# Graph layers on one core: row offsets worked out by VectorE, and a second hand-fetched tile taken over whole by ScalarE

## The chip, the cores and the metric

The kernel runs on one core of a Trainium2 chip. The metric is the time of one execution on the device in microseconds (us); lower is better. The comparison is between the kernel before and the kernel with the change below, both on the same inputs. A change of less than about 0.2% can't be told from none here.

## The reference

A graph of 12,500 nodes with 128 features each and 400,000 edges, sorted by destination node, goes through two message-passing layers, each followed by a residual sum and a layer norm:

```python
# layer 0, relational: a message is a row of a table picked by (type, source)
hr = einsum('ni,rio->rno', x, weight)                 # 3 relations
msg = hr[rel_type, src] * norm[:, None]
x = layernorm(x + relu(segment_sum(msg, dst)))
# layer 1: an edge network
msg_in = concat([x[src], x[dst], edge_features])      # 128 + 128 + 64
messages = silu(msg_in @ W1 + b1) @ W2 + b2
agg = segment_sum(messages, dst) / clip(count, 1)
gate, transform = sigmoid(...), tanh(...)             # of [x, agg]
x = layernorm(x + layernorm(gate * x + (1 - gate) * transform) * gamma + beta)
```

What costs time is that every edge needs one row of 512 bytes (128 float32) out of a table in device memory, twice: once out of `hr` (source and relation, pass one) and once out of `hs`, the table x @ W1[0:128] (source, pass two).

## The kernel before

The kernel runs in phases, one after the other: tables (`phase_tables`), pass one over the edges (`phase_relational`, about 108 to 3906 us of the span), the node update (`phase_nodes`), pass two over the edges (`phase_messages`, about 4050 to 7892 us), and the final update (`phase_update`).

Both passes take the 400,000 edges in 391 steps (GROUPS) of 1024 edges, that is 8 tiles of 128 edges (GROUP = 8, P = 128). Eight steps make one body of a hardware loop (STEPS = 8); there are 48 bodies, and the last 7 steps stand unrolled behind them. A step has ring buffers for its gathered rows, `G[s % RING]` with RING = 4.

Who fetches the rows: GpSimd (POOL), with one indirect DMA per tile of 128 rows (L351 in pass one, L766 in pass two). Pass one then lets TensorE sum the rows of a tile by destination with a one-hot matrix that VectorE (DVE) made; VectorE adds the result to `HU`. In pass two TensorE puts the edge part and the destination part into PSUM, VectorE adds the gathered rows to it (`pre`, L948), ScalarE (ACT) applies silu (`A`, L829), and TensorE sums `A` by destination one step later.

Two tiles of each body are not left to GpSimd whole (BY_HAND = 2). They are the last two of the body's last step (s == 7). Their rows are fetched one DMA per row, by SyncE (SP) and by ScalarE's queue, out of row numbers that stand in SBUF: `by_row` loads up to 28 numbers into registers (L99, a TENSOR_LOAD), and for each row issues one DMA at a computed address (L103). SP has the first of the two tiles in both passes. In pass one ScalarE's queue has the second, 64 rows at s == 0 and 64 at s == 4. In pass two ScalarE's queue has only 64 rows of it, in shares of 12, 12, 12, 12, 8, 8 (ACT_SHARES) behind the activations of steps 0 to 5, and GpSimd gathers the other 64 rows with an indirect DMA of its own (`gather_half`, L773), behind the 6 whole tiles of step 7.

In pass one the row number is 3 * source + type; VectorE works it out once, at the start, for all 12,288 rows (L449), while GpSimd starts on its first gather. In pass two the row number is the source number, read from the input.

The waits that matter: GpSimd may gather step g of pass two once `pre` of step g - 4 has been added (`wait_apart(pool, h_added, g + 1, passed)` with a credit of RING), and step g of pass one once VectorE has ended step g - 3. `hand_free` tells that the buffer of hand-fetched rows (`GH`) may be overwritten: after L947 (the addition of the two hand-fetched tiles in pass two). DMAs of SP and ScalarE are issued by their queues in program order; an activation and what its queue issues next overlap.

Of the kernel before, what the change touches and what calls it, by code (L numbers as in the profile page):

```python
# [21 lines left out]
F32 = mybir.dt.float32  # L22
I32 = mybir.dt.int32
RMAX = bass.bass_isa.ReduceOp.max

P = 128
NODES = 12500
EDGES = 400000
D = 128
# [9 lines left out]
SP_SHARES = (28, 28, 24, 24, 24)  # L39
ACT_SHARES = (12, 12, 12, 12, 8, 8)  # L40
ACT_ROWS = sum(ACT_SHARES)
HALF = 4
# [10 lines left out]
CHUNKS = BLOCKS // CH  # L53
UW = D + 1
BANK = 512
CREDIT = P


def ds(i, n=1):
    return bass.ds(i, n)  # L60
# [20 lines left out]

def tiles_of(i, s, by_hand_too=0):

    if by_hand(i, s):
        return GROUP - BY_HAND + by_hand_too
    return LAST_TILES if is_last(i, s) else GROUP


def landed(i, s, by_hand_too=0):


    per_body = STEPS // RING * GROUP - (BY_HAND - by_hand_too if s % RING == RING - 1 else 0)
    return 16 * (per_body * i + GROUP * (s // RING) + tiles_of(i, s, by_hand_too))


def by_row(nc, eng, engine, table, idx, rows, to, done):


    _, picked = nc.values_load_multi_w_load_instructions(  # L99
        idx, engines=[engine], min_val=0, max_val=table.shape[0] - 1,  # L100
        skip_runtime_bounds_check_because="the rows of the table bound the inputs' node numbers")
    for r, row in zip(rows, picked):
        eng.dma_start(to[r:r + 1, :], table[ds(row), :]).then_inc(done[r % len(done)], 16)  # L103

# [190 lines left out]

def phase_relational(nc, keep, meta, wts, hand, hr, update_weights):

# [4 lines left out]
    with ExitStack() as stack:  # L302
# [10 lines left out]
        GH = b.sb("GH", [P, BY_HAND * P])  # L313
        hand_src, hand_typ = (b.sb(f"hand_{n}", [1, BY_HAND * BODIES * P], I32) for n in ("src", "typ"))
        hand_idx = hand_src
        acc, acc_x = ps[:, 0:D], ps[:, 512:512 + D]
# [22 lines left out]
        iota_ready = b.sem("r_iota_ready")  # L339
        hand_loaded, hand_ready, hand_free = b.sem("hand_loaded"), b.sem("hand_ready"), b.sem("hand_free")  # L340
        hand_sp = [b.sem(f"hand_sp{i}") for i in range(4)]
        hand_act = [b.sem(f"hand_act{i}") for i in range(4)]
# [22 lines left out]
        @block.sync  # L365
        def _(sp):
            sp.dma_start(hand_src[:, :], hand[0:1, 0:BY_HAND * BODIES * P]).then_inc(hand_loaded, 16)
            sp.dma_start(hand_typ[:, :], hand[1:2, 0:BY_HAND * BODIES * P]).then_inc(hand_loaded, 16)
            for to, of in loads:
                sp.dma_start(to, of).then_inc(weights_loaded, 16)  # L370
            sp.wait_ge(hand_ready, 1)
            with sp.Fori(0, BODIES) as i:
                wait_apart(sp, hand_free, i + 1, passed)
                for r in range(0, P, 16):
                    by_row(nc, sp, mybir.EngineType.SP, hr, hand_idx[0:1, ds(2 * i * P + r, 16)], range(r, r + 16),
                           GH[:, 0:P], hand_sp)

        @block.scalar
        def _(act):
            def load(h, m):  # L380
                act.dma_start(meta_sb[m][:, :, :], meta[ds(h), :, :, :].rearrange("o p a c -> (o p) a c")).then_inc(meta_loaded[m], 16)
                act.dma_start(w_sb[m][:, :], wts[ds(h), :, :].rearrange("o p c -> (o p) c")).then_inc(w_loaded[m], 16)

            load(0, 0)
            act.wait_ge(hand_ready, 1)
            act.wait_ge(folded, 2)
            nc.scalar.activation(keep["w2b"][:, :], fold_ps[:, 0:2 * D], ACT.Copy)
            nc.scalar.activation(keep["b2b"][:, :], fold_ps[:, 2 * D:4 * D], ACT.Copy)
            def step(i, s, g):
                m = s // HALF  # L390
                if s % HALF == 0 and not (i is BODIES and m == 1):
                    act.wait_ge(step_done, RING + 1 + g + 1)
                    load(2 * i + m + 1, 1 - m)
                if s % HALF == 0 and i is not BODIES:
                    if m == 0:
                        wait_apart(act, hand_free, i + 1, passed)
                    for r in range(m * P // 2, (m + 1) * P // 2, 16):
                        by_row(nc, act, mybir.EngineType.Activation, hr, hand_idx[0:1, ds((2 * i + 1) * P + r, 16)],
                               range(r, r + 16), GH[:, P:2 * P], hand_act)

            in_bodies(act, step)

        @block.vector
        def _(dve):
# [18 lines left out]
            def back(g, s):  # L423
# [5 lines left out]
                with dve.If(lo < hi):  # L429
                    with dve.Fori(lo + 1, hi + 1) as k:  # L430
# [276 lines left out]
def phase_messages(nc, keep, meta, edges, dst_row, hand, w1e, hs):  # L707
# [3 lines left out]
    with ExitStack() as stack:  # L711
# [50 lines left out]
        def _(pool):  # L762
# [7 lines left out]

            def gather_half(s):
                col = (s % HALF) * GROUP + GROUP - 1
                nc.gpsimd.indirect_dma_start(  # L773
                    out=GH[0:P - ACT_ROWS, P:2 * P], out_offset=None, in_=hs,
                    in_offset=bass.IndirectOffsetOnAxis(ap=meta_sb[s // HALF][0:P - ACT_ROWS, 0, col:col + 1], axis=0),
                ).then_inc(gathered[s % RING], 16)

            def step(i, s, g):
# [5 lines left out]
                gather(s, tiles_of(i, s))  # L784
                if by_hand(i, s):

                    wait_apart(pool, hand_free, i + 1, passed)
                    gather_half(s)

# [29 lines left out]
        def _(act):  # L819
# [4 lines left out]
            act.sem_inc(silu_done, 2)  # L824
            act.dma_start(hand_rows[1][:, :], hand[0:1, 2 * P - ACT_ROWS:2 * P]).then_inc(hand_loaded[1], 16)
            act.wait_ge(a_ones, 2)
            def step(i, s, g):
                act.wait_ge(h_added, RING + g + 1)
# [3 lines left out]
                if s % HALF == 1 and not (i is BODIES and m == 1):  # L832
                    load(2 * i + m + 1, 1 - m)
                if s < len(ACT_SHARES) and i is not BODIES:
                    if s == 0:
                        wait_apart(act, hand_free, i + 1, passed)
                        wait_apart(act, hand_loaded[1], 16 * (i + 1), passed)
                    first, n = sum(ACT_SHARES[:s]), ACT_SHARES[s]
                    by_row(nc, act, mybir.EngineType.Activation, hs, hand_rows[1][0:1, first:first + n],
                           range(P - ACT_ROWS + first, P - ACT_ROWS + first + n), GH[:, P:2 * P], hand_act)  # L840
                    if s == len(ACT_SHARES) - 1:
                        act.dma_start(hand_rows[1][:, :], hand[0:1, ds((2 * i + 4) * P - ACT_ROWS, ACT_ROWS)]).then_inc(hand_loaded[1], 16)

            in_bodies(act, step)
            act.wait_ge(hand_loaded[1], 16 * (BODIES + 1))

        @block.vector
        def _(dve):
# [59 lines left out]
            def step(i, s, g):  # L908
# [28 lines left out]
                with dve.If(lo < hi):  # L937
                    wait_apart(dve, hx_done, base + hi, passed)
                dve.wait_ge(gathered[s % RING], landed(i, s, 1))
                dve.wait_ge(silu_done, g + 1)  # L940
                n = GE
                if by_hand(i, s):
                    n = GE - BY_HAND * P
                    for part in range(4):
                        dve.wait_ge(hand_sp[part], 4 * P * (i + 1))
                        dve.wait_ge(hand_act[part], 4 * ACT_ROWS * (i + 1))
                    nc.vector.tensor_tensor(pre[s % 2][:, n:GE], h_ps[s % 2][:, n:GE], GH[:, :], ALU.add).then_inc(hand_free, 1)  # L947
# [373 lines left out]
def build_program(nc, x, xT, meta, wts, dst_tiles, dst_row, hand, edges, w0, w1sd, w1e, b1, w2T, b2, wgt_top, wgt_bot,  # L1321
                  bgt, gamma, beta, out):
    hr = nc.dram_tensor("hr", (NPAD * NREL, D), F32).ap()
    hs = nc.dram_tensor("hs", (NPAD, D), F32).ap()
    x1 = nc.dram_tensor("x1", (CHUNKS * P, CH * D), F32).ap()
    x1T = nc.dram_tensor("x1T", (D, NPAD), F32).ap()
    with ExitStack() as stack:
# [20 lines left out]
        phase_tables(nc, keep, xT, w0, dst_tiles, hr)  # L1348
        phase_relational(nc, keep, meta, wts, hand, hr, (w2T, wgt_top, wgt_bot, b2, bgt, gamma, beta))
        keep["Hd"] = b.sb("Hd", [P, BLOCKS * D])  # L1350
        phase_nodes(nc, keep, x, w1sd, b1, x1, x1T, hs)
        phase_messages(nc, keep, meta, edges, dst_row, hand, w1e, hs)
        phase_update(nc, keep, x1, x1T, out)
# [53 lines left out]
```

## Time and profile before

| | |
|---|---|
| median of 3 runs | 8211.13 us (8211.11 to 8214.36) |
| the profiled execution | 8200.35 us, of it a span of 8198.5 us |
| granted TensorE clock, mean over the span | 0.758 |
| busy share of the span | POOL 73%, PE 58%, DVE 47%, ACT 9% |
| gathers of GpSimd | 3029 in pass one, 3029 + 48 in pass two |
| rows fetched by hand | SP 6144 + 6144, ScalarE's queue 6144 + 3072 |

The span runs from the first to the last instruction of the profiled execution. A busy engine works; an idle one waits for a semaphore or for its next instruction. Since GpSimd has the largest share, the first question is what its idle 27% are, and in which phase.

### The profile page before, as it was taken

What the parts mean: (1) busy time and instruction counts of PE and PEld (TensorE: products, weight loads), DVE (VectorE), ACT (ScalarE), POOL (GpSimd) and SP (SyncE); (2) the same over time, 40 slices, a digit from 0 to 9 for tenths busy, and PEclk for the clock granted to TensorE, in tenths of its full rate; (3) what the DMA queues carried; (4) which work ended last, traced back from release to release, by engine and by line L of the source; (5) the groups of instructions that cost most, each with busy time, mean ns of one, the idle gap of its engine ahead of it and who ended that gap; (6) DMA issues with size and microseconds to landing.
All of it is one profiled execution on the core that took longest, in us unless ns stands there. A gap on an engine that the chain in (4) does not pass through costs nothing. (4 is left out here: it accounts for less than half of the span.)

```text
span 8198.5 us, 170260 instructions
## 1 busy us (share of the span) xinstructions
PE 4761.4 (58%) x27732; PEld 4383.5 (53%) x27733; DVE 3817.2 (47%) x8505; ACT 713.1 (9%) x853; POOL 5970.6 (73%) x6188
## 2 busy tenths in 40 slices
PE   5333444444444444444566667677777777777763
PEld 3333343334444444444556666666666777777763
DVE  3333333434444444444544444444444555555569
ACT  1000000000000000000211111111111111111125
POOL 4777777777777777777277777777777777777774
PEclk7566656666666666666888888888888989989886
DMA  4222222222222222222544444444444444444422
GB/s 161 58 58 58 58 58 58 57 58 58 58 58 57 58 58 57 58 57 57 168 139 132 137 135 137 137 133 137 135 137 137 131 140 137 132 140 129 140 92 65
DMA packets 446957, 812.85 MB, mean 99 GB/s; under 512 B 176549, under 2 KB 237014, under 8 KB 443766
## 3 DMA queue, kind: packets, MB, share of 16 engines
q0 software_dynamic: 195392, 398.98, 17.1%
q1 hardware_dynamic: 157846, 342.35, 12.4%
q10 hardware_dynamic: 92450, 60.99, 2.4%
q14 instruction: 1253, 10.26, 0.4%
q8 instruction: 16, 0.26, 0.0%
HBM read 756.81 MB, written 44.96 MB: 98 GB/s over the span
## 5 line engine op out<-in xcount | busy, mean ns | idle before, releaser
L351 POOL DMA_INDIRECT G<-hr,idx x3029 | 2871.0, 948 | 981.6 <-issue 960.1
L766 POOL DMA_INDIRECT mG<-hs,mmeta_sb x3029 | 2858.9, 944 | 950.0 <-issue 912.7
L485 PE MATMUL ps<-G,S 128*128 128x128 f32 x6064 | 1259.6, 392 | 1770.6 <-DMA G<-hr,idx 1311.0
L485 PEld LDWEIGHTS ps<-G,S 128*128 128x128 f32 x6064 | 1184.4, 299 | 1838.6 <-issue 1009.1
L982 PE MATMUL ps<-Hd,ST 128*128 x6256 | 1026.8, 331 | 974.4 <-DVE ST L865 969.7
L982 PEld LDWEIGHTS ps<-Hd,ST 128*128 128x128 f32 x6256 | 941.6, 238 | 1130.1 <-issue 1130.1
L419 DVE TENSOR_SCALAR S<-ps,rel,w_sb 128x128 f32<-128x128 f32 x3128 | 1033.1, 404 | 14.3
L948 DVE TENSOR_TENSOR pre<-ps,mG 128x1024 f32<-128x1024 f32 (+1 forms) x391 | 465.6, 1191 | 1203.3 <-DMA mG<-hs,mmeta_sb 997.1
L988 PE MATMUL ps<-A,mS 128*128 128x129 f32 x6256 | 829.4, 289 | 0.2 <-ACT A L829 0.2
L988 PEld LDWEIGHTS ps<-A,mS 128*128 128x128 f32 x6256 | 805.7, 208 | 0.4 <-ACT A L829 0.4
L976 PE MATMUL ps<-w1e_sb,ea 128*128 128x256 f32 x3128 | 747.4, 382 | 39.1 <-DMA ea<-in_edges 36.4
L829 ACT ACTIVATE A<-pre 128x1024 f32<-128x1024 f32 x391 | 413.6, 1058 | 3370.0 <-DVE pre L948 3337.0
L865 DVE TENSOR_TENSOR ST<-dst_all,ps 128x1024 f32<-128x1024 int32 x391 | 476.4, 1219 | 340.8 <-issue 267.2
L428 DVE TENSOR_TENSOR HU<-HU,ps 128x128 f32 x391 | 111.7, 286 | 1120.4 <-PE ps L485 993.0
L976 PEld LDWEIGHTS ps<-w1e_sb,ea 128*128 128x128 f32 x3128 | 566.5, 191 | 105.5 <-issue 40.6
L485 PE MATMUL ps<-G,S_x 128*128 128x128 f32 x1492 | 349.3, 427 | 381.5 <-DVE S_x L419 381.5
L485 PEld LDWEIGHTS ps<-G,S_x 128*128 128x128 f32 x1492 | 322.1, 327 | 407.1 <-DVE S_x L419 407.1
L861 DVE TENSOR_TENSOR mS<-ps,mrel 128x1024 f32<-128x1024 f32 x391 | 478.9, 1225 | 13.5
L415 DVE TENSOR_SCALAR rel<-dstf,neg_kb 128x8 f32<-128x8 f32 x391 | 100.5, 257 | 652.1 <-issue 652.1
L671 ACT ACT_TABLE_LOAD x7 | 9.0, 1283 | 3798.5 <-PEq L302 3793.2
L419 DVE TENSOR_SCALAR S_x<-ps,rel_x,w_sb 128x128 f32<-128x128 f32 x776 | 256.3, 404 | 3.5
L982 PE MATMUL ps<-Hd,ST_x 128*128 x1552 | 207.7, 292 | 0.0
(121 smaller groups left out, 2841.2 us busy)
## 6 DMA issues: line engine op xcount, KB each, us to landing
dst_all<-in_dst_row SPq DMA_DIRECT2D x391, 512.0 KB
ea<-in_edges SPq DMA_DIRECT2D x391, 256.0 KB
GH<-hr SPq DMA_DIRECT2D x6144, 0.5 KB
GH<-hr ACTq DMA_DIRECT2D x6144, 0.5 KB
mGH<-hs SPq DMA_DIRECT2D x6144, 0.5 KB
mGH<-hs ACTq DMA_DIRECT2D x3072, 0.5 KB
G<-hr,idx POOLq DMA_INDIRECT x3029
mG<-hs,mmeta_sb POOLq DMA_INDIRECT x3029
```

Of the source, the lines that this page charges most:

```text
L351: nc.gpsimd.indirect_dma_start(out=G[s % RING][:, u * P:(u + 1) * P], out_offset=None, in_=hr, in_offset=bass.IndirectOffsetOnAxis(ap=idx[ ...
L419: last = nc.vector.tensor_scalar(out[:, u * P:(u + 1) * P], iota_ps, rel_t[:, u:u + 1], w_sb[m][:, c0 + u:c0 + u + 1], ALU.is_equal, ALU.mult)
L428: nc.vector.tensor_tensor(HU[:, ds(lo * UW, D)], HU[:, ds(lo * UW, D)], acc, ALU.add).then_inc(acc_free, 1)
L485: last = nc.tensor.matmul(out, onehot[:, u * P:(u + 1) * P], rows, start=(u == 0), stop=(u == GROUP - 1))
L766: nc.gpsimd.indirect_dma_start(out=G[s % RING][:, u * P:(u + 1) * P], out_offset=None, in_=hs, in_offset=bass.IndirectOffsetOnAxis(ap=meta ...
L829: nc.scalar.activation(A[s % 2][:, :, 0:D], pre[s % 2][:, :].rearrange("p (u f) -> p u f", u=GROUP), ACT.Silu).then_inc(silu_done, 1)
L861: return nc.vector.tensor_tensor(out[:, :].rearrange("p (u n) -> p u n", u=GROUP), nodes, dsts, ALU.is_equal)
L865: return nc.vector.tensor_tensor(out[:, :], dst_all[s % RING][:, :], node_ps[:, ds(k)].to_broadcast([P, GE]), ALU.is_equal)
L948: nc.vector.tensor_tensor(pre[s % 2][:, 0:n], h_ps[s % 2][:, 0:n], G[s % RING][:, 0:n], ALU.add).then_inc(h_added, 1)
L976: last = nc.tensor.matmul(h_ps[s % 2][:, 2 * v * P:2 * (v + 1) * P], ea[s % RING][:, v * P:(v + 1) * P], w1e_sb[:, :], start=(2 * v * P % ...
L982: last = nc.tensor.matmul(h_ps[s % 2][:, u * P:(u + 1) * P], onehot_T[:, u * P:(u + 1) * P], Hd[:, ds(k * D, D)], start=False, stop=True, ...
L988: last = nc.tensor.matmul(out, onehot[:, u * P:(u + 1) * P], A[s % 2][:, u, :], start=(u == 0), stop=(u == GROUP - 1))
```

## The change

- `by_row` no longer gets row numbers but byte offsets, and sees the table and the buffer as bytes: one row is 512 elements of uint8 at offset `at`, in place of one row of 128 float32 at row number `row`.
- VectorE works the offsets out in pass one's start: after 3 * source + type (now into `hand_typ`) it multiplies that by 512, and multiplies the source numbers by 512 in place, two instructions over 1x12544 int32. SP and ScalarE's queue wait for both (`hand_ready` at 3 in place of 1). SP then stores the source offsets to device memory (`hand_at`), where pass two reads them.
- Pass two: `gather_half` is gone. ScalarE's queue fetches all 128 rows of the second tile, in shares of 20, 16, 16, 16, 16, 16, 16, 12. Share 0 of a body goes out at the end of the body before (once ahead of the loop), share s + 1 behind the activation of step s.

```diff
-ACT_SHARES = (12, 12, 12, 12, 8, 8)
-ACT_ROWS = sum(ACT_SHARES)
+ACT_SHARES = (20, 16, 16, 16, 16, 16, 16, 12)
...
-def by_row(nc, eng, engine, table, idx, rows, to, done):
+def by_row(nc, eng, engine, table, offsets, rows, to, done):
     _, picked = nc.values_load_multi_w_load_instructions(
-        idx, engines=[engine], min_val=0, max_val=table.shape[0] - 1,
+        offsets, engines=[engine], min_val=0, max_val=(table.shape[0] - 1) * ROW_BYTES,
...
-    for r, row in zip(rows, picked):
-        eng.dma_start(to[r:r + 1, :], table[ds(row), :]).then_inc(done[r % len(done)], 16)
+    flat = table.rearrange("n f -> (n f)").bitcast(U8).rearrange("(o b) -> o b", o=1)
+    for r, at in zip(rows, picked):
+        eng.dma_start(to[r:r + 1, :].bitcast(U8), flat[:, ds(at, ROW_BYTES)]).then_inc(done[r % len(done)], 16)
...
-            sp.wait_ge(hand_ready, 1)
+            sp.wait_ge(hand_ready, 3)
+            sp.dma_start(hand_at, hand_src[:, :]).then_inc(hand_stored, 16)
...
             nc.vector.scalar_tensor_tensor(out=hand_idx[:, :], in0=hand_src[:, :], scalar=float(NREL), in1=hand_typ[:, :],
                                            op0=ALU.mult, op1=ALU.add).then_inc(hand_ready, 1)
+            dve.wait_ge(hand_ready, 1)
+            nc.vector.tensor_scalar(hand_idx[:, :], hand_idx[:, :], float(ROW_BYTES), None, ALU.mult).then_inc(hand_ready, 1)
+            nc.vector.tensor_scalar(hand_src[:, :], hand_src[:, :], float(ROW_BYTES), None, ALU.mult).then_inc(hand_ready, 1)
...
                 gather(s, tiles_of(i, s))
-                if by_hand(i, s):
-
-                    wait_apart(pool, hand_free, i + 1, passed)
-                    gather_half(s)
...
+            def take(share, i):
+                if share == 0:
+                    wait_apart(act, hand_free, i + 1, passed)
+                    wait_apart(act, hand_loaded[1], 16 * (i + 1), passed)
+                first, n = sum(ACT_SHARES[:share]), ACT_SHARES[share]
+                by_row(nc, act, mybir.EngineType.Activation, hs, hand_rows[1][0:1, first:first + n], range(first, first + n),
+                       GH[:, P:2 * P], hand_act)
...
-                if s < len(ACT_SHARES) and i is not BODIES:
...
+                if i is not BODIES:
+                    take((s + 1) % STEPS, i + (s + 1) // STEPS)
+                    if s == STEPS - 2:
+                        act.dma_start(hand_rows[1][:, :], hand[0:1, ds((2 * i + 3) * P, P)]).then_inc(hand_loaded[1], 16)
```

GpSimd's instructions of pass two, at the end of a body (step 7, then the loop's branch). Before:

```order
L766 DMA mG<-hs,mmeta_sb 128x128 x8
L109 REGISTER_ALU
L766 DMA mG<-hs,mmeta_sb 128x128 x6
L773 DMA mGH<-hs,mmeta_sb 64x128
L66 REGISTER_ALU
L66 COMPARE_AND_BRANCH
```

With the change:

```order
L774 DMA mG<-hs,mmeta_sb 128x128 x8
L111 REGISTER_ALU
L774 DMA mG<-hs,mmeta_sb 128x128 x6
L67 REGISTER_ALU
L67 COMPARE_AND_BRANCH
```

One gather in 63 is gone; nothing else stands differently.

ScalarE's instructions of pass two at step 5 (an ISA row ahead of a DMA works out its address; `mhand_rows` holds the row numbers or offsets). Before, with the first of the share's eight rows:

```order
L828 REGISTER_ALU
L829 ACTIVATE A<-pre 128x8x128
L821 ISA
L821 DMA mmeta_sb<-in_meta 128x96
L99 TENSOR_LOAD mhand_rows
L103 ISA
L103 DMA mGH<-hs 1x128
```

With the change, step 5 and then step 6:

```order
L835 REGISTER_ALU
L836 ACTIVATE A<-pre 128x8x128
L818 ISA
L818 DMA mmeta_sb<-in_meta 128x96
L100 TENSOR_LOAD mhand_rows
L105 DMA mGH<-hs 1x512 x16
L835 REGISTER_ALU
L836 ACTIVATE A<-pre 128x8x128
L100 TENSOR_LOAD mhand_rows
L105 DMA mGH<-hs 1x512 x12
L844 ISA
L844 DMA mhand_rows<-hand_at 1x128
```

The address row ahead of each row's DMA is gone, and each share is longer; steps 6 and 7, which had no share, now have one.

VectorE's instructions at the start of pass one, ahead of its first step. Before:

```order
L410 CAST dstf<-meta_sb 128x32
L449 SCALAR_TENSOR_TENSOR hand_src<-hand_src,hand_typ 1x12288
L452 COPY b_all<-b_sb 128x128
L66 UNCONDITIONAL_BRANCH
L66 ISA
```

With the change:

```order
L415 CAST dstf<-meta_sb 128x32
L454 SCALAR_TENSOR_TENSOR hand_typ<-hand_src,hand_typ 1x12544
L457 TENSOR_SCALAR hand_typ<-hand_typ 1x12544
L458 TENSOR_SCALAR hand_src<-hand_src 1x12544
L460 COPY b_all<-b_sb 128x128
L67 UNCONDITIONAL_BRANCH
```

Two long instructions on one partition now stand between the first one and VectorE's first step.

## Rows read from the trace of the kernel before

**Rows 1.** The page: busy time, share and count by engine.

```profile
PE 4761.4 (58%) x27732; PEld 4383.5 (53%) x27733; DVE 3817.2 (47%) x8505; ACT 713.1 (9%) x853; POOL 5970.6 (73%) x6188
```

**Rows 2.** Groups on POOL: count, busy us, mean ns, idle before, releasers.

```profile
L351 POOL DMA_INDIRECT G<-hr,idx x3029 | 2871.0, 948 | 981.6 <-issue 960.1 <-DVEq L467 19.4 <-DVE idx L408 2.1
L766 POOL DMA_INDIRECT mG<-hs,mmeta_sb x3029 | 2858.9, 944 | 950.0 <-issue 912.7 <-DMA mmeta_sb<-in_meta 33.6 <-DVE pre L948 3.7
L773 POOL DMA_INDIRECT mGH<-hs,mmeta_sb x48 | 43.3, 902 | 14.6 <-issue 14.6
```

**Rows 3.** Windows, pass two and pass one: PE, PEld, DVE, ACT, POOL busy, clock, DMA.

```profile
4050.00:7891.00 3841.00, 2834.70 (x18702) 2612.82 (x18703) 1856.66 (x2484) 472.82 (x437) 2902.09 (x3077) 0.88 0.43 136
108.50:3906.50 3798.00, 1637.71 (x7780) 1543.39 (x7780) 1575.45 (x5066) 0.66 (x2) 2871.04 (x3029) 0.63 0.20 57
```

**Rows 4.** Waits of POOL: total us, times, longest.

```profile
POOL mG L766 <- DMA mmeta_sb<-in_meta: 33.6, 25, 26.3
POOL G L351 <- DVEq L467: 19.4, 54, 3.3
POOL mG L766 <- DVE pre L948: 3.7, 12, 0.3
```

**Rows 5.** Timeline of POOL at a body's end in pass two: start, us.

```profile
6013.40 0.94 POOL L766 DMA_INDIRECT mG<-hs,mmeta_sb  x1 [0.30 <-issue]
6014.65 0.90 POOL L773 DMA_INDIRECT mGH<-hs,mmeta_sb  x1 [0.30 <-issue]
6015.85 0.96 POOL L766 DMA_INDIRECT mG<-hs,mmeta_sb  x1 [0.30 <-issue]
```

**Rows 6.** Tile mGH: min/median/max ns, first and last start us.

```profile
L773 POOL DMA_INDIRECT mGH<-hs,mmeta_sb x48: 899/903/912, 4127.4 to 7823.3; - x48
```

**Rows 7.** Timeline of DVE and POOL at the start of pass one.

```profile
107.42 12.94 DVE L449 SCALAR_TENSOR_TENSOR hand_src<-hand_src,hand_typ 1x12288 int32<-1x12288 int32 x1
108.51 13.15 POOL L351 DMA_INDIRECT G<-hr,idx  x1 [54.78 <-issue]
120.67 2.64 DVE L419 TENSOR_SCALAR S<-ps,rel,w_sb 128x128 f32<-128x128 f32 x8
121.97 0.96 POOL L351 DMA_INDIRECT G<-hr,idx  x1 [0.30 <-issue]
```

**Rows 8.** Groups on DVE by form in the tables phase.

```profile
L254 DVE TENSOR_SCALAR lohi_i<-lohi_i 1x782 int32<-1x782 int32 x1 | 0.6, 557 | 0.0
L267 DVE SCALAR_TENSOR_TENSOR high_bits<-upto,lohi 1x391 int32<-1x391 f32 x1 | 0.6, 554 | 0.0
L270 DVE TENSOR_SCALAR high_bits<-high_bits 1x391 int32<-1x391 int32 x1 | 0.4, 351 | 0.0
```

**Rows 9.** Timeline of ACT and its queue, end of a body and steps 0, 1.

```profile
6022.41 1.06 ACT L829 ACTIVATE A<-pre 128x1024 f32<-128x1024 f32 x1 [11.65 <-DVE pre L948]
6023.49 1.28 ACT L829 ACT_TABLE_LOAD   x1
6034.01 4.74 ACTq L103 DMA_DIRECT2D mGH<-hs  x12
6041.44 0.36 ACTq L821 DMA_DIRECT2D mmeta_sb<-in_meta  x1
```

**Rows 10.** Lines 103 and 99: min/median/max ns, first and last start.

```profile
L103 ACTq FUSED_REGOPS  x9216: 37/37/43, 125.9 to 7812.7; - x197
L103 ACTq MOVE mGH<-hs x3072: 29/29/29, 4066.7 to 7812.8; - x192
L103 ACTq DMA_DIRECT2D mGH<-hs x3072: 231/235/555, 4066.8 to 7812.8; - x192
L99 ACTq TENSOR_LOAD <-hand_src x384: 1199/1217/1394, 124.7 to 3841.9; - x192
L99 ACTq TENSOR_LOAD <-mhand_rows x288: 718/956/1049, 4065.6 to 7808.9; - x144
```

**Rows 11.** Waits in pass one for the rows fetched by hand.

```profile
PE ps L485 <- DMA GH<-hr: 340.3, 46, 16.4
```

More of the change, by code:

```diff
@@ L23 @@
 I32 = mybir.dt.int32
+U8 = mybir.dt.uint8
 RMAX = bass.bass_isa.ReduceOp.max
@@ L54 @@
 UW = D + 1
+ROW_BYTES = 4 * D
 BANK = 512
@@ L79, in by_hand, with tiles_of, landed @@
     return s == STEPS - 1 and i is not BODIES
-def tiles_of(i, s, by_hand_too=0):
+def tiles_of(i, s):
     if by_hand(i, s):
-        return GROUP - BY_HAND + by_hand_too
+        return GROUP - BY_HAND
     return LAST_TILES if is_last(i, s) else GROUP
-def landed(i, s, by_hand_too=0):
-    per_body = STEPS // RING * GROUP - (BY_HAND - by_hand_too if s % RING == RING - 1 else 0)
-    return 16 * (per_body * i + GROUP * (s // RING) + tiles_of(i, s, by_hand_too))
-def by_row(nc, eng, engine, table, idx, rows, to, done):
+def landed(i, s):
+    per_body = STEPS // RING * GROUP - (BY_HAND if s % RING == RING - 1 else 0)
+    return 16 * (per_body * i + GROUP * (s // RING) + tiles_of(i, s))
+def by_row(nc, eng, engine, table, offsets, rows, to, done):
     _, picked = nc.values_load_multi_w_load_instructions(
-        idx, engines=[engine], min_val=0, max_val=table.shape[0] - 1,
+        offsets, engines=[engine], min_val=0, max_val=(table.shape[0] - 1) * ROW_BYTES,
         skip_runtime_bounds_check_because="the rows of the table bound the inputs' node numbers")
-    for r, row in zip(rows, picked):
-        eng.dma_start(to[r:r + 1, :], table[ds(row), :]).then_inc(done[r % len(done)], 16)
+    flat = table.rearrange("n f -> (n f)").bitcast(U8).rearrange("(o b) -> o b", o=1)
+    for r, at in zip(rows, picked):
+        eng.dma_start(to[r:r + 1, :].bitcast(U8), flat[:, ds(at, ROW_BYTES)]).then_inc(done[r % len(done)], 16)
 def wait_apart(eng, sem, value, passed):
@@ L293, in _, with phase_relational @@
                     ranges()
-def phase_relational(nc, keep, meta, wts, hand, hr, update_weights):
+def phase_relational(nc, keep, meta, wts, hand, hand_at, hr, update_weights):
     w2T, wgt_top, wgt_bot, b2, bgt, gamma, beta = update_weights
@@ L313, in phase_relational @@
         GH = b.sb("GH", [P, BY_HAND * P])
-        hand_src, hand_typ = (b.sb(f"hand_{n}", [1, BY_HAND * BODIES * P], I32) for n in ("src", "typ"))
-        hand_idx = hand_src
+        hand_src, hand_typ = (b.sb(f"hand_{n}", [1, BY_HAND * (BODIES + 1) * P], I32) for n in ("src", "typ"))
+        hand_idx = hand_typ
         acc, acc_x = ps[:, 0:D], ps[:, 512:512 + D]
@@ L340, in phase_relational @@
         hand_loaded, hand_ready, hand_free = b.sem("hand_loaded"), b.sem("hand_ready"), b.sem("hand_free")
+        hand_stored = b.sem("hand_stored")
         hand_sp = [b.sem(f"hand_sp{i}") for i in range(4)]
@@ L366, in _ @@
         def _(sp):
-            sp.dma_start(hand_src[:, :], hand[0:1, 0:BY_HAND * BODIES * P]).then_inc(hand_loaded, 16)
-            sp.dma_start(hand_typ[:, :], hand[1:2, 0:BY_HAND * BODIES * P]).then_inc(hand_loaded, 16)
+            sp.dma_start(hand_src[:, :], hand[0:1, :]).then_inc(hand_loaded, 16)
+            sp.dma_start(hand_typ[:, :], hand[1:2, :]).then_inc(hand_loaded, 16)
             for to, of in loads:
                 sp.dma_start(to, of).then_inc(weights_loaded, 16)
-            sp.wait_ge(hand_ready, 1)
+            sp.wait_ge(hand_ready, 3)
+            sp.dma_start(hand_at, hand_src[:, :]).then_inc(hand_stored, 16)
             with sp.Fori(0, BODIES) as i:
@@ L376, in _ @@
                            GH[:, 0:P], hand_sp)
+            sp.wait_ge(hand_stored, 16)
         @block.scalar
@@ L384, in _ @@
             load(0, 0)
-            act.wait_ge(hand_ready, 1)
+            act.wait_ge(hand_ready, 3)
             act.wait_ge(folded, 2)
@@ L726, in phase_messages @@
         GH = b.sb("mGH", [P, BY_HAND * P])
-        hand_rows = [b.sb(f"mhand_rows{i}", [1, n], I32) for i, n in enumerate((P, ACT_ROWS))]
+        hand_rows = [b.sb(f"mhand_rows{i}", [1, n], I32) for i, n in enumerate((P, P))]
         pre = [b.sb(f"pre{i}", [P, GE]) for i in range(2)]
@@ L769, in gather @@
                     ).then_inc(gathered[s % RING], 16)
[L771 to L776, printed above, removed]
             def step(i, s, g):
@@ L824, in _ @@
             act.sem_inc(silu_done, 2)
-            act.dma_start(hand_rows[1][:, :], hand[0:1, 2 * P - ACT_ROWS:2 * P]).then_inc(hand_loaded[1], 16)
+            act.dma_start(hand_rows[1][:, :], hand[0:1, P:2 * P]).then_inc(hand_loaded[1], 16)
             act.wait_ge(a_ones, 2)
+            def take(share, i):
[5 more added lines that the diff above has]
+                       GH[:, P:2 * P], hand_act)
             def step(i, s, g):
@@ L833, in step @@
                     load(2 * i + m + 1, 1 - m)
-                if s < len(ACT_SHARES) and i is not BODIES:
[L835 to L842, printed above, removed]
+                if i is not BODIES:
+                    take((s + 1) % STEPS, i + (s + 1) // STEPS)
+                    if s == STEPS - 2:
+                        act.dma_start(hand_rows[1][:, :], hand[0:1, ds((2 * i + 3) * P, P)]).then_inc(hand_loaded[1], 16)
+            take(0, 0)
             in_bodies(act, step)
             act.wait_ge(hand_loaded[1], 16 * (BODIES + 1))
+            for n in range(4):
+                act.wait_ge(hand_act[n], 4 * P * BODIES + 4 * ACT_SHARES[0])
         @block.vector
@@ L938, in step @@
                     wait_apart(dve, hx_done, base + hi, passed)
-                dve.wait_ge(gathered[s % RING], landed(i, s, 1))
+                dve.wait_ge(gathered[s % RING], landed(i, s))
                 dve.wait_ge(silu_done, g + 1)
@@ L945, in step @@
                         dve.wait_ge(hand_sp[part], 4 * P * (i + 1))
-                        dve.wait_ge(hand_act[part], 4 * ACT_ROWS * (i + 1))
+                        dve.wait_ge(hand_act[part], 4 * P * (i + 1))
                     nc.vector.tensor_tensor(pre[s % 2][:, n:GE], h_ps[s % 2][:, n:GE], GH[:, :], ALU.add).then_inc(hand_free, 1)
@@ L1324, in build_program @@
     hs = nc.dram_tensor("hs", (NPAD, D), F32).ap()
+    hand_at = nc.dram_tensor("hand_at", (1, BY_HAND * (BODIES + 1) * P), I32).ap()
     x1 = nc.dram_tensor("x1", (CHUNKS * P, CH * D), F32).ap()
@@ L1348, in build_program @@
         phase_tables(nc, keep, xT, w0, dst_tiles, hr)
-        phase_relational(nc, keep, meta, wts, hand, hr, (w2T, wgt_top, wgt_bot, b2, bgt, gamma, beta))
+        phase_relational(nc, keep, meta, wts, hand, hand_at, hr, (w2T, wgt_top, wgt_bot, b2, bgt, gamma, beta))
         keep["Hd"] = b.sb("Hd", [P, BLOCKS * D])
         phase_nodes(nc, keep, x, w1sd, b1, x1, x1T, hs)
-        phase_messages(nc, keep, meta, edges, dst_row, hand, w1e, hs)
+        phase_messages(nc, keep, meta, edges, dst_row, hand_at, w1e, hs)
         phase_update(nc, keep, x1, x1T, out)
```

## The prediction

> **What bounds the kernel now.** I read the page first, for the busiest engine: GpSimd, busy for 5970.6 us [rows 1]. Then its groups, to see what its idle time is made of. The reader is to see in them that the idle time ahead of a gather is nearly all "issue", time in which it waited for nobody: 960.1 of 981.6 us in pass one and 912.7 of 950.0 us in pass two [rows 2]. Per gather of pass two that is 912.7 + 33.6 + 3.7 = 950.0 over 3029, or 0.31 us with the one long wait of 26.3 us at the start included [rows 4], and the timeline at a body's end shows the plain case: gathers of 0.94 us start 1.25 us apart, with 0.30 us of issue between them [rows 5]. So GpSimd is saturated at 1.25 us per tile although it shows as busy three quarters of the time: 2902.1 of 3841 us in pass two, 2871.0 of 3798 us in pass one [rows 3]. The cross-check is the body. The 48 half gathers start from 4127.4 to 7823.3 us [rows 6], so a body takes 3695.9 / 47 = 78.64 us; 62 gathers of 1.248 us and one of 0.90 + 0.30 make 78.6. There is no room for anything else. What GpSimd waited for outside its own issue after the starts is below 20 us in pass one and below 11 us in pass two, nearly all of it in pieces no longer than the usual 0.3 us gap; only one is 3.3 us [rows 4]. In both passes the time follows from the number of GpSimd's gathers, and every other engine (VectorE 1857 of 3841 us, TensorE 2835 of 3841 us in pass two [rows 3]) follows it, up to three steps behind.
>
> **The gather that goes.** 48 half gathers took 43.3 us and 14.6 us of issue ahead of them stood with them: 57.9 us, 1.21 us per body [rows 2, 5]. They have half the rows of a whole one and nearly its price. They are on GpSimd's own chain, so all of it comes off pass two: **-57.9 us**. Its wait for `hand_free` costs no row of its own.
>
> **What ScalarE's queue takes over.** It issues 128 rows per body where it issued 64. A row costs it now an address computation (37 ns), a MOVE (29 ns) and the DMA (235 ns) with short gaps [rows 10]; twelve take 4.74 us, and the first of a share is the longest of them [rows 9], so 0.39 us is the pitch. The order shows the address row gone. What is left lies between 0.26 us (MOVE gone too: the 235 ns and a gap) and 0.39 us (nothing gained); I take 0.39 less the 37 ns and the 29 ns gap that goes with each small instruction, 0.32 us, since the other pieces stay. Loads of registers cost 0.72 us for 8 numbers, 0.96 for 12 and 1.22 for 16 (the least and the median of pass two, the median of pass one [rows 10]), so 0.06 us per number; shares of 20, six of 16 and 12 make 1.45 + 7.3 + 0.96 = 9.7 us. With about 0.4 us for the long first row of each of 8 shares (3.2), two loads of node numbers (0.8), one of offsets (0.3) and the table load of 1.28 us [rows 9], a body costs the queue 41.0 + 9.7 + 3.2 + 0.8 + 0.3 + 1.3 = 56.3 us of a body of 77.4 us; with the old pitch 65. It isn't the bound.
>
> What waits behind it: the activations. Share 0 (20 rows, about 8.4 us) now stands ahead of activation 0 and the table load of the next body, so that silu may come some 5 us late in steps 0 and 1; a step of 8 gathers lasts 10.0 us and a step's queue work about 7.0 us, so it catches up by 3 us a step. Nobody who is late by that reaches GpSimd, which needs only that `pre` of four steps back is added: three steps, 30 us of room. Then the last share: `pre` of step 6, activation, 12 rows (1.0 + 0.4 + 3.9 us) and a landing of some 2 us (a rough estimate, of no weight against the room below) make about 8.5 us, against 6 gathers of step 7, 7.5 us. So step 7 may be 1 to 3 us late by hand rows, against the same 30 us of room. Cost: 0. Without that cover each us of lateness would cost 48 us in all.
>
> **VectorE's two multiplications.** A TENSOR_SCALAR on int32 took 351 ns for 391 elements and 557 ns for 782 [rows 8]: 0.527 ns per element. For 12,544 elements that is 351 + 12,153 * 0.527 = 6.76 us each, 13.5 us for both. The instruction ahead of them grows by 256 elements of (12,937 - 554) / (12,288 - 391) = 1.04 ns [rows 7, 8], 0.3 us. What is behind them is VectorE's first step, ready at about 134.5 us in place of 120.7 us. GpSimd can gather three steps ahead of it, 24 gathers or 30 us, so VectorE's lateness itself costs nothing, and the hand rows of pass one (first needed in step 7) neither.
>
> But there is a second path. GpSimd's first gather took 13.15 us where all others take 0.94, and it ended 1.3 us after VectorE's long instruction did (107.42 + 12.94 = 120.36; 108.51 + 13.15 = 121.66) [rows 7]. The nearest reading is that the long VectorE instruction held the gather up; that the first gather of a program is slow by itself and the ends agree by chance is the other. If it was held up, two more such instructions, back to back, hold up the next gather: 13.5 + 0.3 us, perhaps one gather slipping between. And GpSimd is the chain. Bounds: 0 (they don't hold it up), 13.8, and 26.4 (they run at 1.04 ns per element, as the first did, and hold it up). I take 13.8: the short rows of the same operation and type give the speed, the long row the blocking. **+13.8 us.** The row of the first gather has a rule beside it. The Trainium skill, page "SBUF — State Buffer", section "Who interferes with whom", says that a `tensor_scalar` of VectorE in a two-port mode takes the port pair it shares with GpSimd for the whole instruction, and the other engine is fully blocked. By that rule the sum is -44 us; if the first gather's length were its own, it would be -58 us. The trace agrees with the rule as far as one row can.
>
> **Faster rows elsewhere.** In pass one TensorE waits 340.3 us in 46 bodies for hand rows [rows 11], 7.4 us each. It looks like much, and ends earlier with a shorter pitch (128 rows * 0.07 = 8 us less on either queue). But GpSimd doesn't wait for TensorE there, except once for 3.3 us [rows 4]; at most 3 us come of it. I count 0. SP's rows in pass two get shorter too, and its loads less late: also 0. The store of the offsets (50 KB) goes on SP's queue beside the gathers.
>
> **The sum.** -57.9 + 13.8 = -44.1 us. Against the profiled execution: 8200.35 - 44.1 = 8156.3 us. The median of the runs is 10.8 us above the profiled one, which concerns no term, so 8211.1 - 44.1 = **8167 us**, 0.54% faster.
>
> **Rivals.**
> 1. The two multiplications don't hold GpSimd up. For it: only one row shows a hold-up, at the program's very first gather, and the held-up instruction there had two inputs in SBUF, these have one. Time: 8211.1 - 57.9 = 8153 us. Chance 0.2.
> 2. They run at 1.04 ns per element and hold it up: 8211.1 - 57.9 + 26.4 = 8180 us. Against it stand the two short rows. Chance 0.05.
> 3. The gain is used up in pass two: GpSimd takes the earlier start of each body and then waits for `pre`, because hand rows or silu come late by more than 30 us at some bodies. It would need 1 us or more of wait per body: 8195 to 8215 us. Against it: GpSimd's waits for `pre` are 3.7 us in 12 pieces today [rows 4]. Chance 0.06.
> 4. Slower: ScalarE's queue becomes the bound, because a row of 512 one-byte elements costs more to issue than one of 128 words. 15.3 us of a body are not rows, so GpSimd's 77.4 us are reached at a pitch of (77.4 - 15.3) / 128 = 0.485 us, and 0.2% slower than before at (78.64 - 15.3 + 0.06) / 128 = 0.495 us. The nearest row so dear is the slowest DMA, 0.555 us, or 0.62 with its gaps [rows 10]: then a body takes 0.62 * 128 + 15.3 = 94.7 us, 17.3 us over, and pass one's 128 rows per queue with 8 loads take about 93 us, 15 us over: together some 1500 us, 9700 us. Against it: the bytes and the number of transfers are the same. Chance 0.04, with another 0.01 for any pitch between.
>
> **How the numbers follow.** The forecast has 0.62, rivals 1 to 4 have 0.2, 0.05, 0.06 and 0.05, and 0.02 is left for a gain beyond rival 1 (the 3 us of pass one and shorter waits at the starts). Faster by over 0.2% (16.4 us; less can't be told from no change by a measurement of this kernel): 0.62 + 0.2 + 0.05 + 0.02 = 0.89. Within 0.2%: 0.06. Slower: 0.05. The range takes in rival 1 with the 3 us (8150) and rival 2 (8180), and 3 to 5 us on either side, since runs of one kernel here differ by that: 8147 to 8185 us.
>
> **What would show it.** The group of 48 half gathers gone, pass two's body at 77.4 us; GpSimd's gathers still 0.94 us with 0.30 us of issue. In the first 30 us of pass one, one or two gathers of 6 to 14 us beside the two new VectorE instructions of 6.8 us each: if they are 0.94 us, rival 1 is right. On ScalarE's queue a pitch of 0.32 us and no FUSED_REGOPS. Activations of steps 0 and 1 some us behind `pre`. Wrong would be a wait of GpSimd for `pre` in pieces of over 1 us, or a row's DMA well above 235 ns.

## The result and the profile after

The changed kernel takes 8165.19 us (median of 5 runs, 8163.1 to 8172.57) against 8211.13 us before (5 runs, 8211.1 to 8214.36): ratio 0.9945, 95% interval 0.993 to 0.9959. The prediction was 8167 us.

GpSimd's groups after, as count, busy us, mean ns, idle before [rows 2]:

```profile
L354 POOL DMA_INDIRECT G<-hr,idx x3029 | 2890.2, 954 | 978.3 <-issue 963.3 <-DVEq L475 11.0 <-DVE idx L413 4.0
L774 POOL DMA_INDIRECT mG<-hs,mmeta_sb x3029 | 2865.3, 946 | 952.4 <-issue 905.7 <-DMA mmeta_sb<-in_meta 35.1 <-DVE pre L953 11.6
```

The 48 half gathers are gone, and what GpSimd waits for beside its own issue has hardly changed. (The mean of 954 ns in pass one holds the two long gathers at its start, shown below; without them it is 946 ns there too.) The windows of pass two and pass one after, with the columns of [rows 3]:

```profile
4068.00:7859.00 3791.00, 2859.17 (x18699) 2642.84 (x18700) 1860.57 (x2484) 474.26 (x438) 2865.35 (x3029) 0.88 0.47 138
105.90:3920.70 3814.80, 1646.68 (x7780) 1549.90 (x7780) 1587.95 (x5068) 0.66 (x2) 2890.17 (x3029) 0.63 0.22 56
```

Pass two became 50 us shorter, pass one 17 us longer. The start of pass one shows where 12 of these 17 us are; the timeline of POOL and then of DVE (start, us) [rows 7]:

```profile
105.92 18.96 POOL L354 DMA_INDIRECT G<-hr,idx  x1 [53.73 <-issue]
125.17 7.14 POOL L354 DMA_INDIRECT G<-hr,idx  x1 [0.30 <-issue]
132.62 0.95 POOL L354 DMA_INDIRECT G<-hr,idx  x1 [0.30 <-issue]
```

```profile
104.82 13.20 DVE L454 SCALAR_TENSOR_TENSOR hand_typ<-hand_src,hand_typ 1x12544 int32<-1x12544 int32 x1
118.06 6.68 DVE L457 TENSOR_SCALAR hand_typ<-hand_typ 1x12544 int32<-1x12544 int32 x1
124.67 6.68 DVE L458 TENSOR_SCALAR hand_src<-hand_src 1x12544 int32<-1x12544 int32 x1
```

The first gather ends at 124.88 us, just behind the first multiplication (124.74); the second ends at 132.31, 0.96 us behind the second one (131.35). Both together cost 26.10 us, where the first two before cost 13.15 + 0.96 = 14.11 us: 12.0 us lost.

The other 5 us, and a good part of why the two profiled spans differ by 31.7 us (8198.5 to 8166.8) and the medians by 45.9, are in the mean of all gathers: 946 ns where it was 944. The exact difference is 2.3 ns, and times 6058 gathers that is 14 us. The experiments below had to say whether the change does this.

The rows of ScalarE's queue and of SP in pass two after [rows 10]:

```profile
L105 ACTq MOVE mGH<-hs x6164: 29/29/30, 4069.1 to 7809.3; - x199
L105 ACTq DMA_DIRECT2D mGH<-hs x6164: 228/235/991, 4069.2 to 7809.3; - x199
```

No FUSED_REGOPS stands with them any more; the MOVE and the DMA's 235 ns stay. ScalarE around the end of a body [rows 9]:

```profile
6007.42 1.06 ACT L836 ACTIVATE A<-pre 128x1024 f32<-128x1024 f32 x1 [11.55 <-DVE pre L953]
6008.47 4.13 ACTq L105 DMA_DIRECT2D mGH<-hs  x12
6012.77 0.23 ACTq L844 DMA_DIRECT2D mhand_rows<-hand_at  x1
6015.97 1.06 ACT L836 ACTIVATE A<-pre 128x1024 f32<-128x1024 f32 x1 [7.49 <-DVE pre L953]
6017.79 6.93 ACTq L105 DMA_DIRECT2D mGH<-hs  x20
6027.32 1.28 ACT L836 ACT_TABLE_LOAD   x1 [10.29 <-issue]
6029.62 1.06 ACT L836 ACTIVATE A<-pre 128x1024 f32<-128x1024 f32 x1 [1.01 <-DVE pre L953]
```

Twenty rows take 6.93 us with the long first one; most of them start 0.32 us apart. The body that follows starts with the table load at 6027.32, 2.6 us after the last row (6024.72): that is the loop's turn, and it wasn't in the count. Activation 0 still waits for `pre` here, so silu is not late. One body earlier it started at 5951.06 us, straight behind the table load, and `pre` had been ready since 5950.47 us: late by 0.6 us, not by the some 5 us that the prediction allowed for.

The waits for hand rows, of VectorE in pass two and of TensorE in pass one:

```profile
DVE pre L952 <- DMA mGH<-hs: 147.1, 40, 4.6
PE ps L493 <- DMA GH<-hr: 58.4, 8, 10.2
```

TensorE's fell from 340.3 us [rows 11] to 58.4 us, and little came of it: about 2 us, as the last part works out.

### The profile page after: what moved, and what is told of

The parts are those of the page before. It is cut to its first block and busy times, and to the rows that moved or that the text cites. A ratio compares the mean times of both kernels' runs of the same rounds, so it can differ in the third digit from the quotient of the medians.

```text
span 8166.8 us, 154949 instructions
## 1 busy us (share of the span) xinstructions
PE 4791.6 (59%) x27732; PEld 4419.5 (54%) x27733; DVE 3833.2 (47%) x8507; ACT 713.2 (9%) x853; POOL 5953.0 (73%) x6140
## 5 line engine op out<-in xcount | busy, mean ns | idle before, releaser
L774 POOL DMA_INDIRECT mG<-hs,mmeta_sb x3029 | 2865.3, 946 | 952.4 <-issue 905.7
L987 PE MATMUL ps<-Hd,ST 128*128 x6256 | 1054.1, 338 | 928.8 <-DVE ST L870 924.1
L987 PEld LDWEIGHTS ps<-Hd,ST 128*128 128x128 f32 x6256 | 967.8, 244 | 1084.1 <-issue 1084.1
```

What stands on the lines that cost most here:

```text
L774: nc.gpsimd.indirect_dma_start(out=G[s % RING][:, u * P:(u + 1) * P], out_offset=None, in_=hs, in_offset=bass.IndirectOffsetOnAxis(ap=meta ...
L987: last = nc.tensor.matmul(h_ps[s % 2][:, u * P:(u + 1) * P], onehot_T[:, u * P:(u + 1) * P], Hd[:, ds(k * D, D)], start=False, stop=True, ...
```

## The experiments

Times below are medians. Kernels with a name that begins with e1 to e4 ran on one chip (before there: 8215.11 us, 15 runs), e5, e7, e8 and e9 on another (before there: 8200.05 us, 9 runs). Across the two, ratios are compared.

**e1_numbers: the half gather gone, offsets not used.** The edit to the changed kernel:

```diff
...
-    for r, at in zip(rows, picked):
-        eng.dma_start(to[r:r + 1, :].bitcast(U8), flat[:, ds(at, ROW_BYTES)]).then_inc(done[r % len(done)], 16)
+    for r, row in zip(rows, picked):
+        eng.dma_start(to[r:r + 1, :], table[ds(row), :]).then_inc(done[r % len(done)], 16)
...
-            nc.vector.tensor_scalar(hand_idx[:, :], hand_idx[:, :], float(ROW_BYTES), None, ALU.mult).then_inc(hand_ready, 1)
-            nc.vector.tensor_scalar(hand_src[:, :], hand_src[:, :], float(ROW_BYTES), None, ALU.mult).then_inc(hand_ready, 1)
...
```

> Only the part in pass two: GpSimd's half gather is gone and ScalarE's queue fetches all 128 rows of the tile in the shares of the changed kernel, but out of row numbers, as before, with an address computation per row and without VectorE's two multiplications. Theory: GpSimd's number of gathers sets the time and the queue isn't the bound even at a pitch of 0.39 us (65 us of a body of 77.4): 8211 - 58 = 8153 us, some 12 us faster than the changed kernel. Rival: the byte offsets are needed to make room for the 128 rows; the queue falls behind and GpSimd waits for pre: 8165 us or more. On the 2 to 3 ns by which each of GpSimd's gathers is longer in the changed kernel's profile: if the larger number of rows does it, this kernel shows it too (mean 946 ns); if the shorter pitch does it, not (944 ns).

Measured: 8160.05 us (8155.83 to 8163.3), ratio 0.9935 (0.9922 to 0.9949). GpSimd's groups:

```profile
L353 POOL DMA_INDIRECT G<-hr,idx x3029 | 2878.4, 950 | 980.3 <-issue 958.7 <-DVEq L469 16.4 <-DVE idx L410 5.2
L768 POOL DMA_INDIRECT mG<-hs,mmeta_sb x3029 | 2865.6, 946 | 952.4 <-issue 912.0 <-DMA mmeta_sb<-in_meta 34.7 <-DVE pre L947 5.8
```

In pass two GpSimd shows the same as in the changed kernel, to 0.3 us busy and 0 us idle. So ScalarE's queue holds 128 rows at the long pitch too, and the offsets are not what makes room. Pass one is busy for 11.5 us less than in e4, below (the multiplications), and idle for 2.0 us more. The median is 4.8 us below that of the changed kernel on the same chip, not 12; the profiled runs differ by 7.5 us. Most of the rest lies between the passes (147.3 us from the last gather of pass one to the first of pass two here, 143.8 us in e4, 141 to 148 us over all profiles), which varies from execution to execution.

**e2_half_back: the half gather back, offsets kept.**

```diff
-ACT_SHARES = (20, 16, 16, 16, 16, 16, 16, 12)
+ACT_SHARES = (8, 8, 8, 8, 8, 8, 8, 8)
...
+                if by_hand(i, s):
+                    wait_apart(pool, hand_free, i + 1, passed)
+                    gather_half(s)
...
```

> The changed kernel with GpSimd's gather of 64 rows put back at the end of each body, and 64 rows in eight shares of 8 on ScalarE's queue; byte offsets and the two multiplications stay. Theory: 48 gathers of 1.2 us come back onto GpSimd's chain: 58 us more than the changed kernel, 8223 us, and 12 us slower than before, which is what the two multiplications cost alone. Rival (the gain came from elsewhere, for instance from hand rows that land earlier): between 8165 and 8200 us.

Measured: 8222.26 us (8217.08 to 8229.97, 11 runs), ratio 1.0011 (1.0002 to 1.002). The group that came back:

```profile
L783 POOL DMA_INDIRECT mGH<-hs,mmeta_sb x48 | 43.5, 906 | 14.6 <-issue 14.6
```

43.5 + 14.6 = 58.1 us in the row, 57.4 us in the medians against e4. Against before, what is left of the change (offsets, multiplications, eight shares in place of six) costs 9 us by the ratio and 7.2 us by the medians, where 12 were expected; the interval reaches from 2 to 16 us. The account above would give 12 us of held-up gathers less 2 us in pass one, which fits. The rival, a gain from earlier hand rows, falls.

**e3_spread: the offsets worked out on 128 partitions.**

```diff
+            for row, of in enumerate((src_w, typ_w)):
+                sp.dma_start(hand_at[row:row + 1, :].rearrange("o (p c) -> (o p) c", p=P), of[:, :]).then_inc(hand_stored, 16)
+            sp.wait_ge(hand_stored, 32)
+            sp.dma_start(hand_idx[:, :], hand_at[1:2, :]).then_inc(hand_loaded, 16)
...
-            nc.vector.tensor_scalar(hand_idx[:, :], hand_idx[:, :], float(ROW_BYTES), None, ALU.mult).then_inc(hand_ready, 1)
+            nc.vector.tensor_scalar(typ_w[:, :], typ_w[:, :], float(ROW_BYTES), None, ALU.mult).then_inc(hand_ready, 1)
...
```

> The changed kernel, but the offsets are worked out on 128 partitions with 98 numbers each, stored to device memory and loaded back onto one partition; no VectorE instruction at the start of pass one is longer than about 0.3 us. Theory (long VectorE instructions hold GpSimd's gather up): the first gather falls from 18.96 us and the second from 7.14 us to 0.95 us each, 24 us less than the changed kernel: 8141 us. Rival (the first gather of a program is slow by itself): the first stays at about 13 us and only 12 us are gained: 8153 us. Hand rows start some 5 us after the loads, which is earlier than now; no wait of pass one changes.

Measured: 8139.64 us (8131.89 to 8143.74), ratio 0.9908 (0.9895 to 0.9922), 25.3 us less than the changed kernel on the same chip. The start of pass one, VectorE and GpSimd:

```profile
100.47 0.25 DVE L458 SCALAR_TENSOR_TENSOR handw_typ<-handw_src,handw_typ 128x98 int32<-128x98 int32 x1
100.75 0.21 DVE L461 TENSOR_SCALAR handw_typ<-handw_typ 128x98 int32<-128x98 int32 x1
100.88 0.21 DVE L462 TENSOR_SCALAR handw_src<-handw_src 128x98 int32<-128x98 int32 x1
```

```profile
101.56 1.30 POOL L355 DMA_INDIRECT G<-hr,idx  x1 [50.17 <-issue]
103.16 0.96 POOL L355 DMA_INDIRECT G<-hr,idx  x1 [0.30 <-issue]
```

The first gather takes 1.30 us, the second 0.96 us: 26.10 - 2.26 = 23.8 us less, as the theory has it. That the first gather is slow by itself is excluded; at most 0.35 us (1.30 less 0.95) is its own. The first of VectorE's three instructions holds gathers up too: in e1, where it stands alone with 13.21 us, the gather beside it takes 13.42 us. The hand rows start from 111 us, in time for step 7. This is a version that beats both kernels.

**e4_after: the changed kernel again.**

> The changed kernel once more, for its time on the same chip as the three others and for the length of GpSimd's gathers, 946 ns on average in its first profile and 944 ns in that of the kernel before. If the length belongs to the program: 946 ns again. If it belongs to the execution or the chip: either value, and about 15 us between executions of one kernel (3 ns times 6058 gathers is 18 us). Time: 8165 us.

Measured: 8164.89 us (8163.3 to 8168.73), ratio 0.9942 (0.9928 to 0.9955).

```profile
L354 POOL DMA_INDIRECT G<-hr,idx x3029 | 2889.9, 954 | 978.3 <-issue 959.4 <-DVEq L475 16.2 <-DVE idx L413 2.7
L774 POOL DMA_INDIRECT mG<-hs,mmeta_sb x3029 | 2865.6, 946 | 951.4 <-issue 910.7 <-DMA mmeta_sb<-in_meta 31.3 <-DVE pre L953 9.5
```

The gathers take 946 ns again, and they do in e1, e2 and e3, which share the chip.

**e5_before: the kernel before again,** on the other chip.

> The kernel before once more, for a second profile. In the first its gathers took 944 ns on average, in the five profiles of other kernels since 946 ns, also where nothing that concerns GpSimd was changed. If this belongs to the execution: 946 ns now, and 14 us more than 8200 us, near the median of 8211 to 8215 us. If it belongs to the program: 944 ns again.

Measured: 8201.02 us (one run).

```profile
L351 POOL DMA_INDIRECT G<-hr,idx x3029 | 2870.7, 948 | 985.2 <-issue 959.6 <-DVEq L467 20.7 <-DVE idx L408 4.9
L766 POOL DMA_INDIRECT mG<-hs,mmeta_sb x3029 | 2858.6, 944 | 951.6 <-issue 914.9 <-DMA mmeta_sb<-in_meta 34.8 <-DVE pre L948 1.8
```

944 ns, and so it is in e7, e8 and e9 on that chip. By itself this run would fit "it belongs to the program"; e7, the changed kernel with more rows, has 944 ns there too, and that decides: the length goes with the chip, not with the program. (Each of the two chips was used on one occasion only, so chip and occasion aren't told apart.) The chip with 944 ns ran before at 8200 us, the one with 946 ns at 8215 us, 15 us apart, against 2.3 ns * 6106 = 14 us.

**e8_spread_numbers: row numbers, worked out on 128 partitions.** The edits of e1 and e3 together.

> Row numbers (address computation per row, pitch 0.39 us) as in the kernel without offsets, and the row numbers of pass one worked out on 128 partitions as in the spread kernel; ScalarE's queue fetches all 128 rows in pass two. Against the spread kernel only the offsets are missing. Theory: the pitch hardly matters, since GpSimd's gathers set the time; the gaps ahead of the gathers of pass one are 0.7 ns longer on average with row numbers (306.1 against 305.4 ns in four profiles), 2 to 3 us: 8142 us. Rival: the offsets carry part of the gain in pass two: 8150 us or more.

Measured: 8126.86 us (8121.2 to 8129.89), ratio 0.9911 (0.9897 to 0.9924), against 0.9908 for e3.

```profile
L354 POOL DMA_INDIRECT G<-hr,idx x3029 | 2858.9, 944 | 975.9 <-issue 953.7 <-DVEq L475 17.9 <-DVE idx L416 4.3
L774 POOL DMA_INDIRECT mG<-hs,mmeta_sb x3029 | 2858.1, 944 | 950.8 <-issue 910.3 <-DMA mmeta_sb<-in_meta 34.1 <-DVE pre L953 6.4
```

With and without offsets the ratio is the same to 0.03%, less than the intervals can part. The expected 8142 us was for the other chip; by the ratio, 0.9911 * 8215 = 8142 us. Once nothing holds GpSimd up, the byte offsets bring nothing that can be measured.

**e7_half_more: 64 rows more per body on ScalarE's queue,** into a tile that nobody reads.

```diff
+    for r, at in list(zip(rows, picked))[:extra]:
+        eng.dma_start(spare[r:r + 1, :].bitcast(U8), flat[:, ds(at, ROW_BYTES)]).then_inc(spare_done[r % 4], 16)
...
```

> The changed kernel; in pass two ScalarE's queue fetches 64 more rows per body (half of each share once more, at the same offsets) into a tile that nobody reads. Extra work on one queue alone: 64 rows at 0.32 us are 20.5 us per body. By the prediction's count of the queue (56.3 us of a body of 77.5 us) it is then at 76.8 us, just below the body: 8165 us, at most 10 us more because activations come later. If the count misses waits of the queue (activations that it has to wait for while rows lie ahead), the queue sets the body: each us over 77.5 us costs 48 us, 8200 to 8400 us.

Measured: 8401.73 us (8398.41 to 8411.05), ratio 1.0251 (1.0235 to 1.0266); the changed kernel, at 0.9942, would be at 8152 us there, so 249 us more, 5.2 us per body. The expectation's main case fell; its second, 8200 to 8400 us, held at its upper end. GpSimd in pass two, and the queue around the end of a body:

```profile
L794 POOL DMA_INDIRECT mG<-hs,mmeta_sb x3029 | 2858.2, 944 | 1205.8 <-issue 902.4 <-DMA mmeta_sb<-in_meta 300.9 <-DVE pre L975 2.5
```

```profile
6040.19 2.07 ACTq L123 DMA_DIRECT2D spare<-hs  x6
6042.42 0.23 ACTq L864 DMA_DIRECT2D mhand_rows<-hand_at  x1
6045.31 1.06 ACT L856 ACTIVATE A<-pre 128x1024 f32<-128x1024 f32 x1 [9.26 <-DVE pre L975]
6047.14 6.93 ACTq L121 DMA_DIRECT2D mGH<-hs  x20
6054.16 3.16 ACTq L123 DMA_DIRECT2D spare<-hs  x10
6060.36 1.28 ACT L856 ACT_TABLE_LOAD   x1 [14.00 <-issue]
```

Two pieces were missing from the count of the queue. (The pitch itself was right: ten rows in 3.16 us are nine times 0.325 us and one DMA of 0.235.) The loop's turn, from the last row (6057.32) to the table load (6060.36), is 3.0 us. And once a body the queue stands idle behind its own share: between the end of share 7 (6042.65) and activation 7 (6045.31), 2.7 us, it can go on only when that share's rows have landed and `pre` of step 7 is added. 76.8 + 3.0 + 2.7 = 82.5 us; 5.2 us over 77.4 are 82.6 us. The group tells also how GpSimd comes to wait: not for `pre` (2.5 us) but for `mmeta_sb`, the node numbers of its next four steps, 300.9 us. That load stands on ScalarE's queue behind the rows.

**e9_twice: each of the 128 rows twice.** The same edit with `[:n]`.

> As the kernel with 64 more rows, but each of the 128 rows is fetched twice: 41 us more on ScalarE's queue per body. By the count the queue needs 97.3 us per body and sets pass two: (97.3 - 77.5) * 48 = 950 us more than the changed kernel, 9115 us. This checks the rival in which the queue is the bound, and its price per us. If the queue had nothing to do with the time, 8165 us.

Measured: 9415.69 us (one run).

```profile
L794 POOL DMA_INDIRECT mG<-hs,mmeta_sb x3029 | 2858.1, 944 | 2212.1 <-DMA mmeta_sb<-in_meta 1207.2 <-issue 893.7 <-DVE pre L975 111.2
```

```profile
6023.32 3.81 ACTq L123 DMA_DIRECT2D spare<-hs  x12
6027.29 0.23 ACTq L864 DMA_DIRECT2D mhand_rows<-hand_at  x1
6027.63 1.06 ACT L856 ACTIVATE A<-pre 128x1024 f32<-128x1024 f32 x1 [8.46 <-issue]
6032.15 6.93 ACTq L121 DMA_DIRECT2D mGH<-hs  x20
```

1263 us over the 8152 us, 26.3 us per body, so a body of 103.7 us, where 97.3 us had been counted and 9115 us expected. The two pieces that e7 showed make it about 103 us, but the second is another wait here. Activation 7 stands straight behind the queue's last DMA (6027.52 to 6027.63) and waits for nobody. The queue stops after it: share 0 of the next body starts at 6032.15, and of these 4.5 us the register load takes 1.44. The 2.7 us ahead of that load go to the wait for the next body's offsets, whose load was issued at 6027.29. Both are waits for something that the queue issued itself a moment before. The queue sets the time once it is full, at 48 us for each us, as expected; its level had been put 6.4 us too low, and 5.6 us of that are these two pieces.

## Why the prediction came out, point by point

**GpSimd's chain bounds both passes.** Right, and so in every kernel here but e7 and e9, whose queue was overfilled. With the pitch of 0.39 us, e1 and e8 give ScalarE's queue 8 us more work per body than e4 and e3, and GpSimd's idle time in pass two is 952.4 and 950.8 us against 951.4 and 953.2 us.

**The half gather, -57.9 us.** Right: 57.4 us in the medians of e2 and e4.

**The multiplications hold GpSimd up, +13.8 us.** Right in mechanism (e3), and too large: 12.0 us. VectorE's three instructions lasted 13.6 us longer than the one before (they end 26.53 us after they began, against 12.94), the multiplications at 6.68 us each and not 6.76. The missing 1.6 us are in the second gather. Before, it came free behind the first and ended 2.6 us after VectorE's long instruction; now it is itself the held one and ends 0.96 us after. The prediction charged the multiplications at their full length and gave nothing back for that. The Trainium skill, page "SBUF — State Buffer", section "Who interferes with whom", has a `tensor_scalar` in a two-port mode block GpSimd for the whole instruction; the trace agrees with it, 7.14 us for a gather beside one of 6.68 us. The row that the prediction had set beside this rule was of the other instruction, the one with two inputs.

Not every VectorE instruction holds a gather up. In pass two VectorE's instructions over 128x1024 elements, one operand of them in PSUM, take 1.22 us each and run beside the gathers again and again, and the longest gather there takes 985 ns (min/median/max):

```profile
L774 POOL DMA_INDIRECT mG<-hs,mmeta_sb x3029: 943/947/985, 4068.5 to 7857.5; - x190
```

**Faster rows elsewhere, 0 us.** Slightly wrong. GpSimd's idle time in pass one is 2.0 us less with offsets than without (e4 against e1), within the bound of 3 us that was named. All ten profiles bear it out: counted from the third gather on, it is 923.7 to 924.4 us in the six with offsets and 925.6 to 927.9 us in the four with row numbers. The prediction tied it to one wait of 3.3 us; it is spread over many gaps.

**ScalarE's queue isn't the bound, cost 0.** Right for this change, but its count was too low. The pitch of 0.32 us was met, and the register loads too; missed were the turn of the loop and the wait for what it had just issued itself, 5.7 us together in e7. The queue needs about 62 us of a body of 77.5, not 56. By this count the threshold of rival 4 is to be put at a pitch of (77.4 - 15.3 - 5.7) / 128 = 0.44 us, not 0.485; no run had that pitch. And the room of 30 us was that of one path only: GpSimd waits for the loads of node numbers on the same queue long before it waits for `pre`.

**The sum.** -57.9 + 12.0 - 2.0 = -47.9 us; measured -45.9 and -50.2 us on two occasions. The forecast of -44.1 us was close because its two errors are small, 1.8 and 2.0 us; both made the gain look smaller than it is. The profiled execution's own time would have been a poor base for it. Its 8200.35 us came with gathers of 944 ns and match the chip of e5; the median of 8211 us lies nearer to the other chip's 8215 us. The prediction took the gap of 10.8 us as one that concerns no term, and it is most likely for the larger part the length of every gather, since 2.3 ns times 6106 are 14 us. A term-by-term comparison of the two first profiles would have charged 14 us to the change that do not belong to it.

**What the change is made of.** The gain is all in the half gather. The offsets, the larger part of the code, cost 5 us (e1) to 9 us (e2, uncertain by 7) as they stand, and nothing that can be measured once they are worked out on 128 partitions (e3, e8).

## What to carry to other kernels

Where GpSimd's gathers are the chain, count them, and look for a VectorE instruction beside them that takes many us on few partitions with all its operands in SBUF: at the start of pass one the gathers waited for the end of such instructions. Work out a list on 128 partitions and reload it, and don't do 12,544 elements on one. For a queue that issues DMAs in a loop, add to the sum of its instructions the turn of the loop (2.6 to 3.0 us here) and each place where it waits for what it issued itself, and look at which other loads stand behind it. Before two profiles are compared term by term, look whether an instruction that nobody touched has the same length in both.

## What the hardware showed beside that

- A gather that names 128 rows takes 944 ns on one chip and 946 ns on another in all programs, and one that names 64 rows 902 to 906 ns, so half the rows save 40 ns; with 6058 whole ones on the chain the 2.3 ns between the chips are 14 us, 0.17%, as much as some of the terms here.
- VectorE's wait for GpSimd's gathers in pass two is 915 to 921 us in e1 and e8 (rows at 0.39 us) and 1100 to 1114 us in e4, e3 and the first profile after (0.32 us). It was hidden behind GpSimd's chain. That rows at the short pitch make the gathers land later would fit, but it isn't shown: e2, at 0.32 us with 64 rows fewer on ScalarE's queue, has 1285 us, and the kernel before, at 0.39 us with 64 rows fewer, 978 to 997 us. No run measured the landing itself.
